# Causal attention in an LM tower: three PSUM banks for the scores and two for the maximum pass

## The diff under test

The scores get a third PSUM bank and the maximum pass gives one up: the sum of banks stays at five. The numbers that the engines wait for follow the new counts. The order of the jobs, the shapes and the arithmetic stay.

```diff
-PROBS, MAX_BANKS = 3, 3
+PROBS, MAX_BANKS, SCORE_BANKS = 3, 2, 3
...
             max_ps = pb("max_ps", [P, MAX_BANKS, HALF])
-            score_ps = pb("score_ps", [P, 2, HALF])
+            score_ps = pb("score_ps", [P, SCORE_BANKS, HALF])
...
-                            pool.wait_ge(exp_done, before("SCORE", w, 1, 3))
+                            pool.wait_ge(exp_done, before("SCORE", w, 1, 1 + SCORE_BANKS))
...
-                act.sem_inc(exp_done, 2)
+                act.sem_inc(exp_done, SCORE_BANKS)
...
                             act.activation(prob[:, w["before"].get("BLOCK", 0) % PROBS, w["h"], c:HALF],
-                                           score_ps[:, w["before"].get("SCORE", 0) % 2, c:HALF],
+                                           score_ps[:, w["before"].get("SCORE", 0) % SCORE_BANKS, c:HALF],
                                            ACT.Exp, scale=SCORE_SCALE).then_inc(exp_done, 1)
...
                             pe.wait_ge(exp_done, before("SCORE", w, 1, 1))
-                            pe.matmul(score_ps[:, w["before"].get("SCORE", 0) % 2, c:HALF],
+                            pe.matmul(score_ps[:, w["before"].get("SCORE", 0) % SCORE_BANKS, c:HALF],
...
-                            pe.wait_ge(exp_done, before("VALUE", w, GROUP, GROUP + 2))
+                            pe.wait_ge(exp_done, before("VALUE", w, GROUP, GROUP + SCORE_BANKS))
```

## What the kernel has to compute

```python
# B, S, D, H = 8, 1024, 192, 12; DK = 16; everything is float32
h = take(table, x)                                    # [8, 1024, 192]
# causal attention
n = layernorm(h)
q, k, v = split_heads(n @ Wq.T), split_heads(n @ Wk.T), split_heads(n @ Wv.T)
scores = einsum('bhid,bhjd->bhij', q, k) * DK ** -0.5
attn = softmax(where(causal, scores, -inf), axis=-1)
h = h + (einsum('bhij,bhjd->bhid', attn, v) merged over heads) @ Wo.T
# then, not touched by the change:
h = h + ffn(layernorm(h))   # channel attention, global layernorm, top-2 mixture of experts, global layernorm
```

## Baseline

| What | Before |
|---|---|
| time, median of 3 | 1944.31 us |
| the profiled execution | 1939.99 us, span 1938.2 us |
| TensorE matmul (PE) busy | 1720.1 us (89%) |
| VectorE (DVE) busy | 1121.5 us (58%) |
| ScalarE (ACT) busy | 895.0 us (46%) |
| exponentials, L584 | x1152, mean 489 ns |
| masked maxima, L651 | x768, mean 501 ns, and a read of the accumulator, mean 141 ns |
| plain maxima, L655 | x384, mean 688 ns |
| TensorE clock granted, 300 to 600 us | 1.00 of full speed |
| busy, 300 to 600 us | PE 282.51, DVE 222.76, ACT 186.96 us |

### Its profile

The page is one execution under the profiler, slowest core; times in us unless marked ns, Lnnn a source line. Parts: engine busy times, 40 slices in busy tenths (PEclk is TensorE's granted clock), DMA queues, the critical chain, the costliest instruction groups (busy, mean ns, idle before and its releaser), DMA issues. The chain is left out here.

```text
span 1938.2 us, 29844 instructions
## 1 busy us (share of the span) xinstructions
PE 1720.1 (89%) x10110; PEld 1084.2 (56%) x10110; DVE 1121.5 (58%) x3271; ACT 895.0 (46%) x1921; POOL 448.0 (23%) x443
## 2 busy tenths in 40 slices
PE   3789999999999999999999968988599999999990
PEld 2234444444444444444443247887489999999990
DVE  4777777777777777777777336666432322333207
ACT  1166566666665665565666514223233433333320
POOL 4354312212212112122221122221012210222105
PEclk9699899999999998998999779999699999999995
DMA  3455322222234222222232000000222211222004
GB/s 61 65 84 80 56 34 34 34 34 34 36 49 49 35 34 34 34 34 34 34 40 28 1 14 1 1 1 1 70 62 62 62 30 31 61 61 62 1 1 130
DMA packets 59257, 77.88 MB, mean 40 GB/s; under 512 B 10386, under 2 KB 35348, under 8 KB 59124
## 3 DMA queue, kind: packets, MB, share of 16 engines
q1 hardware_dynamic: 56052, 69.92, 22.0%
q0 software_dynamic: 3072, 6.30, 1.6%
HBM read 31.75 MB, written 6.29 MB: 20 GB/s over the span
## 5 line engine op out<-in xcount | busy, mean ns | idle before, releaser
L584 ACT ACTIVATE prob<-score_ps 128x512 f32<-128x512 f32 (+3 forms) x1152 | 528.0, 489 | 397.7 <-PE score_ps L742 381.9
L651 DVE CUSTOM_DVE_ANT_0 max_ps<-max_ps,mask 128x128 f32<-128x128 f32 (+3 forms) x768 | 369.6, 501 | 95.4 <-PE max_ps L725 92.9
L742 PE MATMUL score_ps<-qs,ks 98*128 98x512 bf16 (+3 forms) x1152 | 382.9, 341 | 39.2 <-ACT prob L584 25.6
L725 PE MATMUL max_ps<-ks,qs 96*128 96x512 bf16 (+3 forms) x1152 | 382.1, 340 | 25.5 <-DMA ks<-part 10.4
L655 DVE TENSOR_REDUCE maxima<-max_ps 128x1 f32<-128x512 f32 x384 | 264.0, 688 | 109.4 <-PE max_ps L725 108.9
L742 PEld LDWEIGHTS score_ps<-qs,ks 98*128 98x128 bf16 x1152 | 115.6, 101 | 372.3 <-ACT prob L584 284.9
L531 POOL TENSOR_SCALAR_AFFINE_SELECT prob<-prob 128x512 f32<-128x512 f32 x192 | 122.5, 638 | 749.8 <-ACT prob L584 749.7
L1580 PE MATMUL z_ps<-pj,act_h 128*128 128x192 f32 x1536 | 278.3, 326 | 0.6 <-DVE pj L1450 0.6
L1369 ACT ACTIVATE act_h<-fc_ps,fcb 128x512 f32<-128x512 f32 x192 | 132.0, 687 | 312.0 <-PE fc_ps L1567 311.9
L1580 PEld LDWEIGHTS z_ps<-pj,act_h 128*128 128x128 f32 x1536 | 256.3, 189 | 13.6 <-ACT act_h L1369 0.9
L760 PE MATMUL o_ps<-prob,v 128*17 128x512 f32 (+3 forms) x2304 | 252.7, 509 | 5.4 <-POOL prob L531 5.4
(11 more groups left out here) (166 smaller groups left out, 1984.9 us busy)
## 6 DMA issues: line engine op xcount, KB each, us to landing
qs<-part SPq DMA_DIRECT2D x144, 128.0 KB
ks<-part SPq DMA_DIRECT2D x144, 128.0 KB
pj<-in_pj_w SPq DMA_DIRECT2D x16, 576.0 KB, 5.3
fc_raw<-in_fc_w SPq DMA_DIRECT2D x16, 384.0 KB, 3.6
fc_raw<-in_fc_w SPq DMA_DIRECT2D x32, 192.0 KB, 3.9
out_rows<-nrm SPq DMA_DIRECT2D x8, 768.0 KB, 3.9
qs<-shift_row SPq DMA_DIRECT2D x96, 4.0 KB
pjb<-in_pj_b SPq DMA_DIRECT2D x16, 96.0 KB, 5.9
```

The costliest lines, as they stand in the source:

```text
L584: act.activation(prob[:, w["before"].get("BLOCK", 0) % PROBS, w["h"], c:HALF], score_ps[:, w["before"].get("SCORE", 0) % 2, c:HALF], ACT.E ...
L651: dve.tensor_tensor_reduce(out=max_ps[:, n % MAX_BANKS, 0:keys], in0=max_ps[:, n % MAX_BANKS, 0:keys], in1=mask[:, HALF - keys:HALF], scal ...
L725: pe.matmul(max_ps[:, n % MAX_BANKS, 0:keys], qs[0:STACK, w["g"], w["h"], P * w["t"]:P * (w["t"] + 1)], ks[0:STACK, w["g"], w["h"], HALF * ...
L742: pe.matmul(score_ps[:, w["before"].get("SCORE", 0) % 2, c:HALF], ks[:, w["g"], w["h"], P * w["kt"]:P * (w["kt"] + 1)], qs[:, w["g"], w["h ...
```

## Forecast, written ahead of the run

TensorE was taken to set the attention's pace, through its own work and its in-order waits. Blocks stayed near 3.04 us, side jobs added some 7 us and the feed-forward part nothing: 1951 us, range 1922 to 1990 us.

## Timing with the edit

Slower: a run takes 3.5% more time than it did.

The changed kernel took 2015.64 us (median of 4 runs, 2013.89 to 2017.31) against 1945.1 us for the kernel before beside it: ratio 1.0347, 95% interval 1.0279 to 1.0415. It is slower by some 70 us, where 1951 us was forecast.

What follows compares the result with a forecast made beforehand.

Steps and rivals of the forecast that it cites:

- TensorE's queue stands still for ScalarE before scores, and the change trades that wait for one on VectorE: Attention: TensorE waits 261.5 us for ScalarE before scores, 42.4 us for VectorE before MAX; the change trades them.
- With two maximum banks the fourth MAX needs the second maximum drained, and the new block is the sum of that chain: Attention block: chain from first score through that drain, MAX and VALUE, about 3.0 us; 2.85 narrower masked, 3.25 with 512 keys.
- The mean over a half stays near 3.04 us, the new wait taking back what the old one gives: Attention, mean block over a half: the new wait on VectorE cancels the gain before scores, leaving about 3.04 us.
- With three score banks the term of the second exponential drops out: Attention block of 3.04 us: fourth score needs only the first exponential, where before it waited for two taking 1.08 us.
- Side jobs of VectorE gain a place on TensorE's path, some 7 us: Attention: ScalarE's side jobs leave TensorE's path, those of busier VectorE join it; 0.3 us a unit over 24 units.
- The strongest way to the other side: Attention: stalls before scores vanish and VectorE's slack covers the rest; 0.1 us a block, 24 units of 12 blocks, 1915 us.

## Looking back

### Why the prediction was wrong

The main cause of the 70 us is the maximum bank that was given up. With both sets at two banks the kernel took 2030.2 us against 1942.2 us before, ratio 1.0453 (1.0406 to 1.05): all of the loss is there without the third score bank. With two banks VectorE can have at most two results ready. It runs dry while TensorE's queue works through VALUE, side jobs and the wait for the drain (ahead of the last block of a unit 0.99 us passed from one maximum to the next across VALUE, where it was 0.60 us), and where VectorE is the engine that paces the block, each such gap is lost.

- **TensorE's queue stands still for ScalarE before scores, and the change trades that wait for one on VectorE: right.** The wait before scores fell from 284.9 us (60 to 1180 us) to 117.4 us, and that before MAX rose from 42.4 to 189.9 us for masked maxima alone.
- **With two maximum banks the fourth MAX needs the second maximum drained, and the new block is the sum of that chain: right in form.** A block with 512 keys and 128 score columns was 2.77 us: 0.48 to the first maximum, 0.61, 0.80 to the fourth MAX, 0.32, and 0.56 for VALUE.
- **The mean over a half stays near 3.04 us, the new wait taking back what the old one gives: wrong, and this step failed.** It set the new chain, at every width of the maxima, against one old block of 512 score columns. Wide maxima stand beside narrow scores here (384 and 512 keys beside 256 and 128 columns). Such blocks were not held by two exponentials of 512 columns: they took 2.2 to 2.4 us, and in the last two blocks of a unit VectorE made its maxima every 0.60 us with no gap. They now take 2.77 to 3.54 us. So the 3.25 us that it put down for the new block with 512 keys was of the right size, and what was missed is the old block beside it, 2.2 to 2.4 us and not 3.04. A unit (one batch, one group of four heads) has twelve blocks, and 23 of the 24 units make maxima beside their scores: over these, the four blocks with 256 or 128 score columns grew by 61.2 us, the other eight by 19.4 us. The mean block of a second-group unit, side jobs included, went from 3.57 to 3.84 us.
- **With three score banks the term of the second exponential drops out: true of the wait, worth next to nothing in time.** Beside two maximum banks, two and three score banks gave nearly the same unit, 46.23 and 46.12 us; that the drain of the maxima holds the block at least as long fits this. Even the first block of half 1, 3.38 us before and 3.10 us after, was 3.10 us with two score banks: so what went away there was not a wait for exponentials; that it was a backlog of VectorE is argued from the shorter operation, which took the same block of the kernel before from 3.38 to 2.88 us.
- **Side jobs of VectorE gain a place on TensorE's path, some 7 us: wrong in reason.** With the multiplication of the normalisation cut to 8 columns, the changed kernel fell by 14 us and the kernel before by 21 us. They were on the path already; the third bank only moved their cost into the next block. In the traces the 23 units got 16.3 and 12.2 us shorter, and the 4 us between are what the clock explains, so none of the difference is shown to be theirs.
- **Left out of the sum: the head, the part of the program before the first score.** It makes 48 maxima with no scores beside them; pairs of a plain and a masked one went from 0.80 to 1.21 us, by width, to about 1.40 us at every width; the first score came 9.5 us later.
- **The strongest way to the other side (a faster kernel, 1915 us) didn't happen.** Its condition, slack on VectorE, is absent in just the blocks where maxima are wide.

The sum of what was measured: 9.5 us in the head, 80.6 us in the 23 units, less 10.2 us in the last unit, less 2.5 us behind it, is but for rounding the 77.3 us between the two profiled spans (the medians are 70.5 us apart). Of the 80.6 us an estimated 10 go with a lower granted clock, at its lower level (0.50) for 81 us of these units in place of 49: a first-group unit of the changed kernel took 51.10 us with 10 us of that and 47.71 us at full clock. Whether the new waits brought the clock down stays open. The last unit makes no maxima, and its gain isn't the bank's alone: the granted clock was 0.73 there before and 0.95 after. That VectorE's own duration makes most of the loss was tried directly: with reads of 128 columns the two splits were 1902.9 and 1911.5 us, 9 us apart in place of 70. What is left in those 9 us is for the most part the head, whose first score came 8.4 us later: a part of the hand-over, 0.70 us of a pair's 0.99, doesn't depend on how long VectorE reads, and wasn't taken apart. A third score bank beside three maximum banks wasn't tried: the kernel would need a ninth PSUM bank, and there are eight.

### What to carry to other kernels

Count banks by the engine that drains them and the longest stretch in which the filling engine's queue is busy elsewhere, and work the sum for each kind of block: an average block hides that a wide tile of one pass stands beside a narrow tile of another. A long total wait names where a queue stands still, not what a buffer there would bring; the next chain may be as long. The Trainium skill, page "Perfetto Trace Analysis", section "Matmuls", says to rotate independent groups of matmuls through PSUM banks so that their evacuation overlaps the next matmuls; here two banks overlapped it in part, 1.40 us a pair in the head, and three fully, 0.94 us with a masked maximum of 256 keys.

### What was not expected of the hardware

- With nothing but MAX in TensorE's queue, two banks didn't keep VectorE busy: at a granted clock of 0.50 the way from the start of one plain maximum (0.69 us) to the next MAX in its bank was 0.75 us, and from there to VectorE's start 0.65 us.
- A masked maximum of 512 keys is recorded as 0.69 us and its read of the accumulator as 0.14 us, but the next maximum starts 0.60 us after it: the records overlap, so VectorE's pace is read from starts, and the release from the end of the read (614.91 + 0.14, fourth MAX at 615.10).
- Moving VALUE ahead of the fourth MAX, with no instruction added, went with 25 us more (2040.3 against 2015.6 us), but an estimated 20 of them go with the granted clock, which stood at its lower level for 142 us of the 23 units against 81; at full clock a unit of the third group was 0.90 us longer.
